# Page copies behind the adapter rows, an earlier x, a new order of the linear layers, and two last units written out by hand

## The chip, the core and the metric

The kernel runs on one core of one Trainium2 chip. The metric is the device time of one execution in microseconds (us); lower is better. Engines: PE (TensorE, matmuls and transposes), DVE (VectorE), ACT (ScalarE), POOL (GpSimd) and SP (SyncE, which only issues DMAs). ACT and POOL issue DMAs too; a row marked SPq or ACTq is the engine's queue issuing one.

## What is computed

Four layers, each added to its input x, 8 sequences of 128 tokens, 512 wide, in float32:

```python
x = x + (x @ W0.T + b0 + lora(x, A0[ids0], B0[ids0]))      # rank 16, one adapter per sequence
x = x + (x @ W1.T + b1 + 2.0 * lora(x, A1[ids1], B1[ids1]))
delta = lora_B @ lora_A * 0.5
x = x + x @ (quantised(W2 + delta) + delta).T               # 8-entry codebook, scales by group of 128
q, k, v = x @ Wq.T, x @ Wk.T, x @ Wv.T                      # 32 query heads, 8 key heads, 128 wide
q, k = rope(rmsnorm(q) * qw), rope(rmsnorm(k) * kw)
k_all = concat(k_cache[block_table], k); v_all = concat(v_cache[block_table], v)   # 16 pages of 32 keys + 128
x = x + softmax(q @ k_all.T / sqrt(128) + mask) @ v_all @ Wo.T
```

## The kernel before

All engines run lists of steps written out by hand, one list per engine, joined by semaphores; no scheduler moves anything. Each float32 operand is kept as a high and a low part, and `three` (L859 to L861) makes a product out of three matmuls. High parts are ACT copies (`..._high`, L527), low parts DVE or POOL subtractions (`..._low`, L1185 on DVE).

**Linear layers**, x transposed, in six groups g of four 128-row chunks o: g = 0, 1 are layer 0 for the two halves of the tokens, 2, 3 layer 1, 4, 5 layer 2. `first_chunks(c)` is group 0 by quarters c of x and W0 as they land. `chunk(g, o)` is a base product of 12 matmuls, `hidden(g)` the adapters' first product, `adapter(g, o)` the second one added in. `adapters(layer)` turns the gathered adapter rows; POOL gathers them by two indirect DMAs (L355 and L357). `lora_delta(k)` makes a quarter of delta. Two banks (pq, pkv) are handed round in a fixed order (D0 to D3, TA0, H0, H1, TA1, H2, H3, WT0 to WT3): each waits until the one ahead of it has been copied out. DVE masks the hidden values by the sequence's own adapter (`hidden_mask`, L1301), and quantises W2 in quarters k: `own_indicators`, `sum_jumps`, `quantised`, `scaled(k)` (L1358), with comparisons `thresholds(k)` on POOL. `weff(k)` (L937) on PE turns the result, `weff_high(k)`, `weff_low(k)` split it. Groups 4 and 5 need it.

**Attention**, in 64 units u = (key head, sequence), software-pipelined over periods j: in a period PE projects unit j + 1 (`project_kv`, `project_q`), scores unit j (`score(j, h)` for 4 query heads), turns and applies the probabilities of unit j - 1 (`turn_probs(u, n)`, `attend(u, n)`, n = 0 to 4) and multiplies unit j - 2 by Wo (`output(u, h)`, which `add(u, h)` adds on DVE, L1475). Periods 0 and 1 are written out, mixed with the last chunks of the linear layers and with `turn_rows(b)`, which turns x back. `w0_high(n)` (ACT) and `w0_low(n)` (POOL, L333) split the first head's weights; `first_high`, `last_high`, `first_low`, `last_low` split the last layer's x.

**SyncE's list.** It loads x, W1, W2 and the small inputs, then copies the 128 pages of the key and value cache into sequence order, one DMA each (`copy_page`, L50 and L51), 16 pages for each sequence: sequences 0 to 3 ahead of the attention, the others in periods 0 to 5, between the loads of x (L255), masks (L261) and weights (L267). It also stores the split x of each sequence (`x_store`, L244), those of sequences 4 to 7 in period 1, when `last_low(1, 3)` on DVE has made the last part. ACT issues the loads of a unit's keys and values (`k_load(u)`, L56, `v_load(u)`, L62), which wait for all 16 pages of their sequence:

```python
            def k_load(u):
                if there(u):
                    if u < B:
                        act.wait_ge(S[f"pages{u}"], 16 * NPP)
                    wait(act, "k_lo", u)
                    load_keys(act, u, kv_batch, k_raw).then_inc(S["ld_k"], 16)
```

## Time and profile before

| | us |
|---|---|
| median of 3 runs (1198.55 to 1200.86) | 1200.44 |
| the profiled execution's own time | 1200.27 |
| its span, first to last instruction | 1198.5 |
| PE busy | 1173.6 |
| DVE busy | 976.6 |
| ACT busy | 829.0 |
| POOL busy | 562.5 |

The profiled execution's time is 1.77 us more than its span, and within the range of the runs. PE's busy time is modelled at the ends of matmuls; what tells is where PE rests and what ended the rest. A PE rest outside the steady periods shortens the kernel only if whatever ended it comes sooner too.

### The profile page before, as it was taken

The page shows a single profiled execution, that of the slowest core. Times are in us where ns is not written, and L with a number is a line of the kernel's source. Part 1 is how long each engine was busy: PE and PEld are TensorE (multiplying, and loading weights), DVE is VectorE, ACT ScalarE, POOL GpSimd, SP SyncE. Part 2 cuts the span into 40 slices and gives each one's busy share as a digit, 9 for nine tenths or more (in the row PEclk, how much of TensorE's full clock was granted, in tenths as well). Part 3 has the DMA queues.
Part 4 walks back from the last instruction along what each step waited for, and adds up shares of the span by engine and source line. Part 5 has one row for each costly group of instructions (what it writes and reads, how often), then busy time and mean ns, then how long its engine had stood idle before and what let it go on. Part 6 is the DMA issues. An engine that isn't in the chain of part 4 may idle for free.

```text
span 1198.5 us, 22283 instructions
## 1 busy us (share of the span) xinstructions
PE 1173.6 (98%) x6848; PEld 1030.4 (86%) x6848; DVE 976.6 (81%) x2023; ACT 829.0 (69%) x2257; POOL 562.5 (47%) x658
## 2 busy tenths in 40 slices
PE   6999999999999999999999999999999999999997
PEld 4877888888888888888888888888888888888886
DVE  6795687788888888888888888888888888888886
ACT  4235876677777777777777777777777777777674
POOL 3996344444544444444444445444454444543330
PEclk8999999999999999999999999999999999999999
DMA  8868998533333433334332343323333233332410
GB/s 296 298 202 238 257 291 284 149 110 100 104 77 107 110 98 103 78 109 111 97 104 77 110 111 94 105 77 111 110 93 102 82 110 109 94 99 72 107 45 36
DMA packets 209544, 151.87 MB, mean 127 GB/s; under 512 B 139705, under 2 KB 178890, under 8 KB 207378
## 3 DMA queue, kind: packets, MB, share of 16 engines
q1 hardware_dynamic: 42514, 114.52, 28.9%
q10 hardware_dynamic: 166464, 34.61, 14.0%
q0 software_dynamic: 448, 1.32, 0.3%
q8 instruction: 56, 0.92, 0.3%
q14 instruction: 62, 0.51, 0.1%
HBM read 144.11 MB, written 39.86 MB: 153 GB/s over the span
## 4 chain that ended last, share of the span: by engine, by line
PE 86%; SPq 5%; DVE 2%; issue 2%; DMA 2%; ACT 1%; POOL 0%; ACTq 0%; DVEq 0%
PE pt L1025 11%; PE sc L859 6%; PE sc L860 6%; PE sc L861 6%; PE py L859 6%; PE py L861 6%; PE py L860 6%; PE pq L861 5%; PE pq L859 5%; PE pq L860 5%; PE po L859 5%; PE po L861 5%; PE po L860 5%; SPq L51 2%; PE pkv L861 2%; PE pkv L860 2%
## 5 line engine op out<-in xcount | busy, mean ns | idle before, releaser
L527 ACT ACTIVATE ph<-pt 128x512 fp32r<-128x512 f32 x320 | 190.1, 594 | 101.4 <-PE py L861 69.7
L1185 DVE TENSOR_TENSOR pl<-pt,ph 128x512 fp32r<-128x512 f32 x320 | 218.5, 684 | 45.7 <-ACT ph L527 45.5
L1475 DVE SCALAR_TENSOR_TENSOR acc<-po,inv_total,acc 128x512 f32<-128x512 f32 x253 | 189.5, 749 | 17.4 <-issue 16.8
L859 PE MATMUL sc<-kh,qh 128*128 128x320 f32 x512 | 163.8, 320 | 2.3 <-DVE mx L1400 1.8
L425 POOL TENSOR_SCALAR k_mean<-sums 128x1 f32<-128x1 f32 x64 | 12.2, 191 | 317.5 <-ACT squares L634 317.4
L860 PE MATMUL sc<-kl,qh 128*128 128x320 f32 x512 | 158.7, 310 | 0.0
L861 PE MATMUL sc<-kh,ql 128*128 128x320 f32 x512 | 158.2, 309 | 0.0
L1400 DVE CUSTOM_DVE_ANT_0 w_first<-sc,mask_u 128x640 f32<-128x640 f32 x128 | 104.6, 817 | 48.4 <-PE sc L861 47.5
L1400 DVE CUSTOM_DVE_ANT_0 probs<-sc,mask_u 128x640 f32<-128x640 f32 x128 | 104.6, 817 | 48.2 <-PE sc L861 47.3
L681 ACT ACTIVATE w_first<-w_first,shift,q_scale 128x640 f32<-128x640 f32 x128 | 118.2, 923 | 4.3
L681 ACT ACTIVATE probs<-probs,shift,q_scale 128x640 f32<-128x640 f32 x128 | 118.2, 923 | 4.2
L446 POOL TENSOR_TENSOR w_first<-w_first 128x512 f32<-128x512 f32 x64 | 83.4, 1303 | 80.3 <-DVE w_first L1416 80.2
L457 POOL TENSOR_TENSOR vl<-v_raw,vh 128x512 fp32r<-128x512 f32 x64 | 83.5, 1304 | 79.4 <-ACT vh L527 79.4
L859 PE MATMUL pq<-w_half,x_unit 128*128 128x512 f32 x256 | 111.1, 434 | 0.4 <-DVE ql L1185 0.4
L451 POOL TENSOR_TENSOR kl<-k_raw,kh 128x512 fp32r<-128x512 f32 x64 | 83.3, 1301 | 48.9 <-ACT kh L527 48.9
L859 PE MATMUL py<-ph,vh 128*128 128x512 f32 x256 | 106.1, 414 | 0.0
L859 PE MATMUL po<-w_half,oh 128*128 128x512 f32 x253 | 104.8, 414 | 0.7 <-DVE ol L1185 0.7
L859 PEld LDWEIGHTS sc<-kh,qh 128*128 128x128 f32 x512 | 96.6, 189 | 8.4 <-DVE mx L1400 2.6
L860 PEld LDWEIGHTS sc<-kl,qh 128*128 128x128 f32 x512 | 96.7, 189 | 5.3
L861 PE MATMUL pq<-w_half,x_unit 128*128 128x512 f32 x256 | 100.8, 394 | 0.0
L464 POOL TENSOR_TENSOR w_half<-w_raw_u,w_half 128x640 fp32r<-128x640 f32 x56 | 88.7, 1584 | 25.0 <-ACT w_half L527 25.0
L861 PE MATMUL py<-ph,vl 128*128 128x512 f32 x256 | 100.3, 392 | 0.0
(279 smaller groups left out, 3326.1 us busy)
## 6 DMA issues: line engine op xcount, KB each, us to landing
kv_batch<-in_pages SPq DMA_DIRECT2D x128, 256.0 KB, 4.0
x_unit<-x_parts SPq DMA_DIRECT2D x62, 512.0 KB, 4.4
w_raw_u<-in_w_units SPq DMA_DIRECT2D x56, 320.0 KB, 4.9
k_raw<-kv_batch ACTq DMA_DIRECT2D x64, 256.0 KB, 3.6
v_raw<-kv_batch ACTq DMA_DIRECT2D x64, 256.0 KB, 2.8
mask_u<-mask_rows SPq DMA_DIRECT2D x64, 256.0 KB, 3.3
x_parts<-parts SPq DMA_DIRECT2D x6, 512.0 KB, 5.6
w_first<-in_w_units SPq DMA_DIRECT2D x1, 2560.0 KB, 10.9
```

The lines of the kernel that those rows point to most:

```text
L446: pool.tensor_tensor(qr[:, :, :], q1[:, :, :], q2[:, :, :], ALU.add).then_inc(S["q_roped"], 1)
L457: pool.tensor_tensor(vl[:, u % 2, :, :], v_raw[:, :, :], vh[:, u % 2, :, :], ALU.subtract)\
L464: pool.tensor_tensor(w[:, 1, w_cols(n)], w_raw_u[:, :], w[:, 0, w_cols(n)], ALU.subtract)\
L527: return act.activation(dst, src, ACT.Copy, **kw)
L681: act.activation(probs[p][:, h, :], probs[p][:, h, :], ACT.Exp, bias=shift[:, p, h:h + 1], scale=q_scale[:, p, h:h + 1], accum_out=total[: ...
L859: pe.matmul(bank, hi, mhi, start=first, stop=False)
L860: pe.matmul(bank, hi, mlo, start=False, stop=False)
L861: return pe.matmul(bank, lo, mhi, start=False, stop=last)
L1025: mm = pe.transpose(pt[:, k % 2, h * T:(h + 1) * T], probs[u % 2][:, h, n * P:(n + 1) * P], ident[:, :])
L1185: return dve.tensor_tensor(dst, src, hi, ALU.subtract)
L1400: dve.tensor_tensor_reduce(out=probs[p][:, h, :].rearrange("p (s k) -> p s k", s=2), in0=sc[:, :, 0:KH], in1=mask_u[:, p, :].rearrange("p ...
L1475: dve.scalar_tensor_tensor(out=acc[:, u % B, :], in0=out_bank(u, h)[:, :], scalar=inv_total[:, u % 2, h:h + 1], in1=acc[:, u % B, :], op0= ...
```

## The change

1. SyncE issues all four quarters of x ahead of the ids and the codebook, and `pages_of(0)` waits until the first layer's adapter rows have landed (`ld_adapt0`).
2. All five engines' lists are re-ordered from the start to the end of period 1. POOL takes `normalise(1)` ahead of the second gather. The steady loop of periods is the same.
3. The loop stops two periods early and the last two units are written out. Units 62 and 63 get banks of their own for their output products, and unit 63's o goes into the q tiles that unit 62 has left (`o_parts`), so that its copy no longer waits for unit 62's products.

```diff
-        last_banks = [sc[:, 0, :], sc[:, 1, :], pq, po]
+        last_banks = {UNITS - 2: [po, sc[:, 0, :], sc[:, 1, :], pq], UNITS - 1: [pkv, pt[:, 0, :], pt[:, 1, :], po]}
...
-            return last_banks[h] if u == UNITS - 1 else po
+            return last_banks[u][h] if u >= UNITS - 2 else po
+        def o_parts(u):
+            return (qh[:, u % 2 - 1, :], ql[:, u % 2 - 1, :]) if u == UNITS - 1 else (oh[:, :], ol[:, :])
...
                 sp.dma_start(xs[:, c, 0:HALF], x_t[c * P:(c + 1) * P, 0:HALF]).then_inc(S[f"ld_x0{c}"], 16)
-                if c == 1:
-                    sp.dma_start(ids_i[:, 0, :], ids0.partition_broadcast(P)).then_inc(S["ld_ids"], 16)
-                    sp.dma_start(ids_i[:, 1, :], ids1.partition_broadcast(P)).then_inc(S["ld_ids"], 16)
-                if c == 3:
-                    sp.dma_start(cb_raw[:, :], codebook.partition_broadcast(P)).then_inc(S["ld_cb"], 16)
+            sp.dma_start(ids_i[:, 0, :], ids0.partition_broadcast(P)).then_inc(S["ld_ids"], 16)
...
             sp.wait_ge(S["ld_table"], 16)
+            sp.wait_ge(S["ld_adapt0"], 32)
             pages_of(0)
...
                     wait(act, "attended", KT * (u + 1))
-                    wait(act, "wo_done", REP * u)
-                    copy(oh[:, :], py[:, :]).then_inc(S["o_hi"], 1)
+                    if u < UNITS - 1:
+                        wait(act, "wo_done", REP * u)
+                    copy(o_parts(u)[0], py[:, :]).then_inc(S["o_hi"], 1)
...
             x_high(2)
-            x_high(3)
             delta_half(0)
-            w0_in_high(2)
             x1_high(0)
-            x1_high(1)
             delta_half(1)
...
+            o_low(v)
+            p_low(u, 0)
+            p_low(u, 1)
+            add(v, 0)
+            p_low(u, 2)
+            p_low(u, 3)
+            p_low(u, 4)
+            add(v, 1)
+            o_low(u)
+            add(v, 2)
+            add(v, 3)
+            for h in range(REP):
+                add(u, h)
```

On PE, early in the first layer, `lora_delta(0)` to `lora_delta(3)` are the four products `<-la,lbt`, and the twelve products `<-parts,w02_split` between them are `first_chunks(1)`. Before:

```order
L876 MATMUL pq<-la,lbt 128x512
L876 MATMUL pkv<-la,lbt 128x512
L859 MATMUL sc<-parts,w02_split 128x512
L860 MATMUL sc<-parts,w02_split 128x512
L861 MATMUL sc<-parts,w02_split 128x512
```

and now:

```order
L887 MATMUL pq<-la,lbt 128x512
L887 MATMUL pkv<-la,lbt 128x512
L887 MATMUL pq<-la,lbt 128x512
L870 MATMUL sc<-parts,w02_split 128x512
L871 MATMUL sc<-parts,w02_split 128x512
L872 MATMUL sc<-parts,w02_split 128x512
```

The third product, `lora_delta(2)`, has moved ahead of the twelve. It waits for `delta_half(1)` on ACT.

On DVE, at the end of the quantisation, `delta<-pkv,scale,delta` is `scaled(3)` and `w02_split<-pq,w02_split` is a `weff_low`. Before:

```order
L1351 TENSOR_TENSOR pkv<-pkv,acc 128x512 x2
L1358 SCALAR_TENSOR_TENSOR delta<-pkv,scale,delta 128x128 x4
L1185 TENSOR_TENSOR w02_split<-pq,w02_split 128x4x128
L1313 SCALAR_TENSOR_TENSOR parts<-sc,bias,parts 128x512 x2
L1313 SCALAR_TENSOR_TENSOR parts<-pt,bias,parts 128x512 x2
```

and now:

```order
L1383 TENSOR_TENSOR pkv<-pkv,acc 128x512 x2
L1217 TENSOR_TENSOR w02_split<-pq,w02_split 128x4x128
L1390 SCALAR_TENSOR_TENSOR delta<-pkv,scale,delta 128x128 x4
L1345 SCALAR_TENSOR_TENSOR parts<-sc,bias,parts 128x512
L1217 TENSOR_TENSOR w02_split<-pq,w02_split 128x4x128
```

`weff_low(2)` has moved ahead of `scaled(3)`, and `weff_low(3)` ahead of three of the four `rows_low(3, o)`.

On ACT, in period 0, `acc<-po` with `parts<-po` is `last_high(1, 3)`, the copies that the last `x_store` of the second half needs; `squares,sums<-pq` is `q_squares(1)`, `probs0` the softmax of unit 0. Before:

```order
L527 ACTIVATE acc<-po 128x4x128
L527 ACTIVATE parts<-po 128x512
L604 ACTIVATE squares,sums<-pq 128x128 x4
L527 ACTIVATE shift<-mx,q_neg 128x1
L681 ACT_TABLE_LOAD
L681 ACTIVATE probs0,total<-probs0,shift,q_scale 128x640
L527 ACTIVATE qh<-pq 128x512
```

and now:

```order
L609 ACTIVATE squares,sums<-pq 128x128 x4
L532 ACTIVATE shift<-mx,q_neg 128x1
L687 ACT_TABLE_LOAD
L687 ACTIVATE probs0,total<-probs0,shift,q_scale 128x640
L532 ACTIVATE qh<-pq 128x512
L532 ACTIVATE shift<-mx,q_neg 128x1
L687 ACTIVATE probs0,total<-probs0,shift,q_scale 128x640
L532 ACTIVATE vh<-v_raw 128x512
L532 ACTIVATE acc<-po 128x4x128
L532 ACTIVATE parts<-po 128x512
L639 ACTIVATE squares,sums<-pkv 128x128
L532 ACTIVATE vnh<-pkv 128x128
```

`last_high(1, 3)` has moved behind two softmaxes and `v_high(1)`; DVE's `last_low(1, 3)` now also stands behind `v_new_low(2)`, which needs the last row here.

## Rows read from the trace of the kernel before

**Rows 1.** Windows: stretch, length, busy PE, PEld, DVE, ACT, POOL, clock, DMA, GB/s

```profile
19.50:21.00 1.50, 0.00 (x0) 0.00 (x0) 1.50 (x4) 1.50 (x4) 0.00 (x0) 1.00 1.14 333
21.00:22.50 1.50, 0.00 (x0) 0.00 (x0) 1.50 (x3) 0.29 (x1) 0.00 (x0) 0.52 1.11 431
300.00:1150.00 850.00, 850.00 (x5098) 755.85 (x5098) 710.83 (x1479) 622.40 (x1730) 386.55 (x455) 1.00 0.35 98
```

**Rows 2.** The chain that ended last: start, duration, what

```profile
15.60 7.29 DMA acc<-in_bm,row_i
...
134.21 0.62 SPq L244
...
212.87 4.58 DMA kv_batch<-in_pages
```

**Rows 3.** Waits from 180 to 222 us, ACT: us in total, times, longest

```profile
ACT shift L527 <- DMA kv_batch<-in_pages: 3.8, 1, 3.8
```

**Rows 4.** Timeline of PE, rest ahead of a row in brackets

```profile
17.68 1.02 PE L876 MATMUL pkv<-la,lbt 64*128 64x512 f32 x2
23.03 1.09 PE L882 MATMUL pq<-ident,acc 128*128 128x128 f32 x4 [4.33 <-DMA acc<-in_bm,row_i]
...
28.52 0.40 PE L859 MATMUL pq<-parts,ah 128*128 128x512 f32 x1
...
96.44 0.66 PE L937 MATMUL pq<-ident,delta 128*128 128x128 f32 x4 [1.62 <-DVE w_split L1185]
...
122.15 0.38 PE L859 MATMUL sc<-kh,qh 128*128 128x320 f32 x1 [0.42 <-ACT acc L527]
...
219.28 1.09 PE L1025 MATMUL pt<-ident,w_first 128*128 128x128 f32 x8 [1.51 <-ACT w_first L681]
```

**Rows 5.** Timeline of SyncE's queue: the four stores; a period's twelve page copies

```profile
134.21 5.52 SPq L244 DMA_DIRECT2D x_parts<-parts  x4
...
199.13 14.23 SPq L51 DMA_DIRECT2D kv_batch<-in_pages  x12
```

**Rows 6.** Timeline of DVE, rest ahead of a row in brackets

```profile
12.40 0.16 DVE L1198 CAST bat_f<-bat_i 128x8 f32<-128x8 int32 x1
...
18.85 0.29 DVE L1263 TENSOR_TENSOR w_raw<-w_raw,ident 128x128 f32<-128x128 f32 x1
...
19.66 3.09 DVE L1185 TENSOR_TENSOR parts<-xs,parts 128x512 fp32r<-128x512 f32 x5
...
31.47 0.69 DVE L1301 SCALAR_TENSOR_TENSOR hid<-pq,own 128x512 f32<-128x512 f32 x1 [1.52 <-PE pq L861]
...
54.43 0.75 DVE L1313 SCALAR_TENSOR_TENSOR parts<-py,bias,parts 128x512 fp32r<-128x512 f32 x1 [1.64 <-ACT parts L567]
...
94.65 1.13 DVE L1358 SCALAR_TENSOR_TENSOR delta<-pkv,scale,delta 128x128 f32<-128x128 f32 x4
```

**Rows 7.** Timeline of ACT

```profile
14.56 1.15 ACT L527 ACTIVATE parts<-xs 128x512 fp32r<-128x512 f32 x2 [0.42 <-DMA xs<-in_x_t]
...
128.95 1.28 ACT L681 ACT_TABLE_LOAD   x1
```

**Rows 8.** DMA to landing: layer 1's second gather; w1; x's quarters

```profile
acc<-in_bm,row_i POOLq DMA_INDIRECT x1, 6.1
...
w_raw<-in_w_t SPq DMA_DIRECT2D x1, 1024.0 KB, 13.0
...
DMA to landing us min/median/max: 3.7/6.6/8.5
```

**Rows 9.** Timeline of POOL: three of the seven `w0_low`

```profile
92.62 5.42 POOL L333 TENSOR_TENSOR w_half<-w_first,w_half 128x768 fp32r<-128x768 f32 x3 [1.08 <-ACT w_half L527]
```

**Rows 10.** Timeline of ACT's queue: `v_load(1)`, issued behind `k_load(1)`

```profile
112.71 2.72 ACTq L62 DMA_DIRECT2D v_raw<-kv_batch  x1
```

**Rows 11.** Timeline of DVE at the end: last `o_low`, last `add`

```profile
1190.98 0.69 DVE L1185 TENSOR_TENSOR ol<-py,oh 128x512 fp32r<-128x512 f32 x1 [0.93 <-ACT oh L527]
...
1195.36 0.75 DVE L1475 SCALAR_TENSOR_TENSOR acc<-po,inv_total,acc 128x512 f32<-128x512 f32 x1
```

More of the change, by code:

```diff
@@ L802, in _ @@
             last_high(1, 1)
+            new_k_high(1)
             last_high(1, 2)
-            v_load(2)
-            new_k_high(1)
             k_load(2)
-            last_high(1, 3)
             q_squares(1)
@@ L811, in _ @@
             softmax(0, 1)
+            v_high(1)
+            last_high(1, 3)
             k_squares(2)
+            v_new_high(2)
             softmax(0, 2)
             softmax(0, 3)
-            v_new_high(2)
+            p_high(0, 0)
             k_high(2)
+            q_squares(2)
+            p_high(0, 1)
+            new_k_high(2)
+            v_load(2)
             rows_out(4)
-            p_high(0, 0)
+            p_high(0, 2)
             softmax(1, 0)
-            p_high(0, 1)
+            q_high(2)
+            p_high(0, 3)
+            rows_out(5)
             softmax(1, 1)
-            new_k_high(2)
-            p_high(0, 2)
-            rows_out(5)
-            q_squares(2)
             rows_out(6)
-            p_high(0, 3)
+            k_load(3)
             softmax(1, 2)
+            p_high(0, 4)
             rows_out(7)
-            q_high(2)
-            p_high(0, 4)
-            k_load(3)
             softmax(1, 3)
-            for j in range(2, PERIODS):
+            for j in range(2, PERIODS - 2):
                 k_squares(j + 1)
@@ L854, in _ @@
                 softmax(j, 3)
+            v, u = UNITS - 2, UNITS - 1
+            o_high(v)
+            for n in range(KT):
+                p_high(u, n)
+            o_high(u)
         @block.tensor
@@ L1075, in _ @@
             adapter(0, 3)
+            hidden(1)
             chunk(1, 0)
             chunk(1, 1)
+            adapters(1)
+            chunk(1, 2)
             adapter(1, 0)
-            chunk(1, 2)
-            adapters(1)
             adapter(1, 1)
@@ L1087, in _ @@
             chunk(2, 1)
+            hidden(3)
             chunk(2, 2)
+            adapter(2, 0)
             chunk(2, 3)
-            hidden(3)
-            adapter(2, 0)
             adapter(2, 1)
@@ L1098, in _ @@
             weff(1)
+            chunk(3, 2)
             adapter(3, 0)
-            chunk(3, 2)
+            weff(2)
             adapter(3, 1)
@@ L1111, in _ @@
             chunk(5, 0)
+            chunk(5, 1)
             project_kv(0)
@@ L1180, in _ @@
                 output(j - 2, 3)
+            v, u = UNITS - 2, UNITS - 1
+            attend(v, 4)
+            turn_probs(u, 0)
+            turn_probs(u, 1)
+            output(v, 0)
+            attend(u, 0)
+            turn_probs(u, 2)
+            attend(u, 1)
+            turn_probs(u, 3)
+            turn_probs(u, 4)
+            attend(u, 2)
+            output(v, 1)
+            attend(u, 3)
+            attend(u, 4)
+            output(v, 2)
+            output(v, 3)
+            for h in range(REP):
+                output(u, h)
         @block.vector
@@ L1599, in _ @@
             inverse(1)
-            for j in range(2, PERIODS):
+            for j in range(2, PERIODS - 2):
                 mask_max(j, 0)
```

235 lines of the change are left out of this document (120 added, 115 removed).

## The prediction

> **What bounds the kernel now.** I read the totals first. PE is busy 98% of the span, and from 300 to 1150 us it never rests [rows 1]; only its rests outside that stretch can be won. Then the chain that ended last: it runs over the adapter rows' DMA, DVE, and then 79 us of SyncE issuing page copies, from the first `x_store` of `for b in range(B // 2, B)` at 134.21 to the last copy at 212.87, whose landing 4.58 us later, at 217.45, lets ACT issue `k_load(7)` [rows 2]. The table of waits says what that costs: ACT stood 3.8 us before that copy, and PE rested 1.51 us at `turn_probs(5, 0)`, at 219.28 [rows 3, 4]. After that PE has no rest again before the last two periods, so whatever is won before 217 counts only as far as SyncE's chain is released sooner. Twelve copies, a period's share, take 14.23 us of SyncE [rows 5]; with the x, w and mask loads between them that is nearly PE's period: SyncE can't catch up.
>
> So the question has four parts: when does DVE get through the linear layers, when does `score(0, 0)` start, when is the first of the four stores released, and what does the tail give. Times are from the span's start.
>
> **Head, to the mask of `hidden(0)`.** Before: PE ends `lora_delta(3)` at 18.70 and rests 4.33 us, until the adapter rows have landed at 22.89; `adapters(0)` starts at 23.03, `hidden(0)` at 28.52, DVE's mask of it (L1301) at 31.47 [rows 2, 4, 6]. Four transposes and 12 matmuls took 5.5 us there; at the full clock they are 3.2 (0.45, and 2.75 at 0.23 each, the distance at which `hidden(0)` itself runs), so 2.3 went to the low clock. The granted clock was full in 19.5 to 21.0 and 0.52, the lower of its two levels (1.2 and 2.4 GHz), in 21.0 to 22.5 [rows 1].
> After: DVE makes the low half of w0's first quarter ahead of x's, and PE starts some 0.45 us sooner. But `lora_delta(2)` stands ahead of `first_chunks(1)` and needs `delta_half(1)`, which now stands behind `x1_high(0)`; ACT's first copy of x's second half ran at 14.56 [rows 7]. So PE rests from 13.35 to about 15.7, then runs D2 (0.95), 12 matmuls (2.8) and D3 (0.95), to 20.5, and `adapters(0)` also waits for D3's copy, 21.2. The ids stand behind all quarters of x, the last of which took 8.5 us, to 11.8 [rows 8]; `adapter_rows` and `codes`, 6.45 us long (12.40 to 18.85), then end at 18.35. The POOL gather starts at 14.2 whatever the ids do, behind POOL's `scales()`.
> The gate on the page copies: in the first layer the second gather took 7.3 us, in the second layer 6.1 [rows 8]. Bounds for the first, freed of page copies: 6.1 (landing 21.7) and 7.3 (22.9). The 1 MB of w1 was in flight beside it anyway, until 21.0. I take 22.0. That leaves DVE last: from 18.35 it has ten 512-wide ops (0.61 each), five identity adds (0.21) and a reciprocal (0.2) before `adapter_a_low(0)` is done, 7.35 us, 25.7 [rows 6]. PE is there at 22.1 + 3.2 = 25.3 if its clock stays up; I take it that it does, its two rests (2.3 and about 1.6 us) being shorter than the 4.33. So `hidden(0)` at 25.7, and 2.95 later, as before, the mask: 28.65.
>
> **DVE, mask to `scaled(3)`.** Before 31.47 to 95.78, 64.3 us, of it 3.94 in four rests (0.18, 0.70, 1.42, and the last 1.64) [rows 6]: 60.4 of work. The new order puts into this stretch `mask_values` (1.8), one more `w1_low` (0.6) and `weff_low(2)` (0.6), and takes out `adapter_b_low(0)` (0.6): 62.8, plus two rests of 0.65 where DVE waits for ACT's copy of `hid`. PE is ahead of DVE all along (it reaches `weff(3)` near 90), so I add no other. `scaled(3)` ends at 92.75. Before, `weff(3)` waited for `weff_low(2)` behind it, until 96.44 [rows 4]; now it starts at 92.8, 3.65 sooner.
>
> **To `score(0, 0)`.** From `weff(3)`, W: ACT copies W^T (+1.2), first weight copy ends +2.0. All seven `w0_high` are behind it now, where three ran ahead of it before; POOL's seven `w0_low` cost six times 1.82 and 1.27 [rows 9]: +14.3. `normal(0)` 1.4, rope of k and q on DVE 2.65, `q_sum(0)` 1.45, then `k_low(0)` 1.3: +21.1. Only then ACT may issue `k_load(1)`, and `v_load(1)` behind it: the v load issued right behind a k load, at 112.71, held ACT's queue 2.72 us and ended 3.2 us after that k load began at 112.25 [rows 10]; I take the 3.2, the room coming free by time: +24.3. Four copies of 0.5 and PE's start: +26.5, so 119.3, against 122.15 before [rows 4]. The 3.65 is now 2.85. Meanwhile PE, which has `chunk(5, 1)` done early, rests about 1 us at `turn_k(0)`; that is hidden in this.
>
> **To the first store.** Before 12.06 us after `score(0, 0)` (122.15 to 134.21). After, `last_low(1, 3)` needs `last_high(1, 3)` and `v_new_high(2)`, which are behind `softmax(0, 1)` and `v_high(1)` on ACT. From the start of `score(0, 0)`: q projected +4.1, rope_q +5.4, then ACT: squares 1.05, first softmax with its table load (1.28) 2.56, `q_high` 0.5, softmax 1.23, `v_high` 0.5, two copies 0.96, squares and v copy 0.42 = 7.2 [rows 7]; DVE 0.9, SyncE 0.05: +13.6. That is 132.9 instead of 134.21: **1.3 us sooner**. SyncE itself is there in time: its start is 6.7 us later (22.0 for 15.3), it reaches the stores of batches 0 and 1 at about 105.8, and is 2 to 3 us early at this one. What follows on SyncE is the same list of issues, so `turn_probs(5, 0)` comes 1.3 us sooner too. PE itself would be there earlier: it had 1.51 us in hand.
>
> **Tail.** Before, the last `o_low` starts at 1190.98 and then four adds, 0.86 apart, the last at 1195.36 [rows 11]. After, the three banks of unit 62 let PE run ahead, and the last `o_low` can start at 1189.9 (`attend(63, 4)` begins at 1188.3 instead of 1189.36), but `add(62, 2)` and `add(62, 3)` now stand behind it: six adds, from 1190.55, last start 1194.85: **0.5 us sooner**. DVE ends the kernel, PE's 1 us is not paid out.
>
> **Sum.** The profiled execution took 1200.27 for a span of 1198.5; the median of the runs is 1200.44, 0.17 more. 1200.27 - 1.3 - 0.5 = **1198.5**.
>
> **Rivals.**
> A, faster: SyncE's chain shrinks. The four stores held it 5.52 us, the first of them 0.62 [rows 2, 5]; four times 0.62 is 2.5. The bound is then PE's own arrival, which has the 1.51 and about 0.5 of its own (2.85 less some 2.3 that the new order of units 0 to 2 costs it at `turn_q(1)`, `score(1, 0)` and `turn_rows(5)`): 1200.27 - 2.0 - 0.5 = 1197.8; with a DVE stretch 1 us shorter than my sum, 1197.
> B, the gate does nothing: the gather lands at 22.9 as before. `hidden(0)` is then at 23.03 + 3.2 = 26.25, 0.55 later: 1199.05. For it: w1 was on the way till 21.0 and the second layer's gather had 6.1 us beside page copies. By the Trainium skill (DMA: Bandwidth & Descriptors, Queues, rings and completion order) an engine takes turns between queue rows and serves one row in ring order; page copies queued on SyncE's row behind w1 would then take no turns from the gather. By that rule the time is B's; the trace doesn't contradict it.
> C, the clock: PE's new rest at 13.35 is 2.3 us long, and before the clock was seen low from 21.0 on, with PE stopped since 18.70 [rows 1, 4]. If it is low in `first_chunks(1)`, that costs the 2.3 us seen for 12 matmuls: D3's copy is done at 23.5, `hidden(0)` starts at 26.7, 1.0 later: 1199.5.
> D, slower than before: the clock is low there and in `first_chunks(2)`, as before. Then `hidden(0)` starts at 29.0 and the mask at 31.95, later than before, `weff(3)` is at 96.1 and the first store at 136.2, 2.0 late, since the new orders of ACT and POOL cost 0.8 up to `score(0, 0)` and 1.5 behind it: 1200.27 + 2.0 - 0.5 = 1201.8. It decides from a mask later than 30.4. A v load that holds ACT for its full 2.7 adds 1.6 to any case.
>
> **How the numbers follow.** My case 0.40 (1197.5 to 1199.3), A 0.28, B 0.12, C 0.12, D 0.08. The likeliest gives 1198.5. Range 1196.3 to 1201.0: down to A with its shorter DVE stretch and with some of the 2.3 us not lost, up to C with a longer load, short of D. 0.2% of the median is 2.4 us, about what a measurement of this kernel can tell. Below 1198.04: most of A and a third of my case, 0.40. Above 1202.84: D with its longer load, 0.06. Between: 0.54.
>
> **What would show it.** PE: a rest of about 2.3 us near 13.4 and 1.6 before `adapters(0)`; clock full in 21 to 28. DVE's first `hid` near 28.65. `weff(3)` near 92.8. `score(0, 0)` near 119.3. First store of batches 4 to 7 near 132.9, last page copy near 211.6, and still a rest of PE of 1 us or more at `turn_probs(5, 0)`. Six adds in a row at the end. Wrong would be: no rest at `turn_probs(5, 0)` (the chain moved elsewhere), or one that grew by over 1 us (SyncE late).

## The result: slower, and the prediction missed it

| | median, us | runs | against before, 95% interval |
|---|---|---|---|
| before | 1200.65 | 4 (1198.55 to 1202.26) | |
| changed kernel | 1205.1 | 4 (1204.63 to 1206.86) | 1.0038 (1.0025 to 1.0050) |

The forecast was 1198.5 (1196.3 to 1201.0), with 0.06 on slower. The profiled execution of the changed kernel took 1206.86, for a span of 1205.1; against the profiled one of before (1200.27, span 1198.5) that is 6.6 us, more than the 4.5 between the medians: it was the longest of the four. What follows on single rows explains this one pair of executions; sizes of causes come from the timed runs further down.

**Where the 6.6 us arose.** A step that both kernels run in the same place tells how far PE is. `project_kv(1)` starts at 116.86 before and 116.91 after: no difference, so in this pair the new head and the new linear layers gained nothing by then. `project_kv(2)` starts 6.07 us later than before (135.61, 129.54), `project_kv(3)` 7.42 us later (153.57, 146.15), and at the first `output` of unit 62 it is still 6.95. The loss lies between 117 and 154 us. The chain of the changed kernel there, followed back from `score(0, 0)` (start, duration, what):

```profile
114.05 1.30 POOL w_first L451
115.34 1.25 POOL kl L456
...
116.67 6.75 DMA k_raw<-kv_batch
...
123.45 0.63 ACT kh L532
124.08 0.49 ACT acc L532
...
124.71 0.60 PE sc L870
```

ACT's cast of the keys, with the rest ahead of it in brackets:

```profile
123.45 0.63 ACT L532 ACTIVATE kh<-k_raw 128x512 fp32r<-128x512 f32 x1 [2.30 <-DMA k_raw<-kv_batch]
```

POOL does `q_sum(0)` and then `k_low(0)`; only then ACT may issue `k_load(1)`, at 116.67. Its keys take 6.75 us; ACT's list has `k_high(1)`, which needs them, one step ahead of `rows_out(3)`, and `score(0, 0)` needs that copy's bank. These two stand in the same order in the kernel before. Before, the same load went out at 112.25 and PE rested 0.42 us here [rows 4, 10]. PE's rows after, the rest ahead of each in brackets:

```profile
95.92 0.63 PE L950 MATMUL pq<-ident,delta 128*128 128x128 f32 x4 [0.78 <-DVE delta L1390]
124.71 0.60 PE L870 MATMUL sc<-kh,qh 128*128 128x320 f32 x1 [2.94 <-ACT acc L532]
134.24 0.66 PE L1004 MATMUL pq<-ident,w_first 128*128 128x128 f32 x4 [1.91 <-POOL w_first L451]
226.23 1.09 PE L1038 MATMUL pt<-ident,w_first 128*128 128x128 f32 x8 [0.40 <-ACT w_first L687]
```

And two windows of the same kernel (stretch, length, busy PE, PEld, DVE, ACT, POOL, granted clock, DMA share, GB/s):

```profile
18.60:21.60 3.00, 3.00 (x8) 2.40 (x8) 2.75 (x10) 2.88 (x6) 0.00 (x0) 0.52 0.92 323
124.70:131.30 6.60, 6.59 (x20) 5.50 (x21) 1.77 (x6) 2.38 (x6) 1.50 (x3) 0.55 0.71 213
```

After the rest of 2.94 us the clock was at its lower level (1.2 GHz) for most of 6.6 us: that work is 3.6 us long at full clock, so about 3.0 went. Rest 2.5 longer than before, clock 3.0, the wait at `turn_q(1)` for POOL's `q_sum(1)` 1.9, less 0.2 for the other rests of this stretch (1.62 before, 1.43 after): 7.2 of the 7.42 seen. The same low clock shows in the upper window, `first_chunks(1)`, behind the head's rest.

The late keys are no accident of this execution, their size is. Four other profiles have the same start of the attention (runs 2, 10, 15 and 16 below): ACT issues `k_load(1)` 20.7 to 20.8 us behind `weff(3)`, `score(0, 0)` starts 27.4 to 27.7 behind it (28.8 here), and PE rests 1.53 to 1.79 us ahead of it, with the clock full behind the rest.

**The rest of the profile after.** Head, in PE's and DVE's rows:

```profile
17.30 1.38 PE L887 MATMUL pq<-la,lbt 64*128 64x512 f32 x2 [3.42 <-ACT delta L532]
24.69 0.66 PE L893 MATMUL pq<-ident,acc 128*128 128x128 f32 x4 [0.69 <-ACT delta L532]
28.30 0.47 PE L870 MATMUL pq<-parts,ah 128*128 128x512 f32 x1 [0.21 <-DVE al L1217]
```

```profile
13.41 0.17 DVE L1230 CAST bat_f<-bat_i 128x8 f32<-128x8 int32 x1 [2.00 <-DMA ids_i<-in_ids]
31.34 0.69 DVE L1333 SCALAR_TENSOR_TENSOR hid<-pq,own 128x512 f32<-128x512 f32 x1 [0.27 <-PE pq L872]
94.66 1.12 DVE L1390 SCALAR_TENSOR_TENSOR delta<-pkv,scale,delta 128x128 f32<-128x128 f32 x4
```

The first mask came at 31.34, where it had been at 31.47 [rows 6]; `weff(3)` 0.5 us sooner than before. SyncE's queue, the four stores and the last twelve pages, to be held against [rows 5]:

```profile
141.09 4.26 SPq L249 DMA_DIRECT2D x_parts<-parts  x4
...
205.57 14.81 SPq L51 DMA_DIRECT2D kv_batch<-in_pages  x12
```

All of it runs 6.4 to 6.9 us later; but so does PE, and its rest at `turn_probs(5, 0)` shrank from 1.51 to 0.40 us. The tail, last `o_low` and last `add` [rows 11]:

```profile
1197.04 0.69 DVE L1217 TENSOR_TENSOR ql<-py,qh 128x512 fp32r<-128x512 f32 x1 [1.04 <-ACT qh L532]
...
1201.94 0.75 DVE L1507 SCALAR_TENSOR_TENSOR acc<-po,inv_total,acc 128x512 f32<-128x512 f32 x1
```

From the wait ahead of `output(62, ...)` (1182.11 before, 1189.06 after) to the end of the last add it is 14.00 us before and 13.63 after: 0.4 us won.

### The profile page after: what moved, and what is told of

It reads as the page before. It is cut to its first block, busy times and chain, and to the rows that moved or that the text cites. A ratio compares the mean times of both kernels' runs of the same rounds, so it can differ in the third digit from the quotient of the medians.

```text
span 1205.1 us, 22283 instructions
## 1 busy us (share of the span) xinstructions
PE 1177.3 (98%) x6848; PEld 1031.5 (86%) x6848; DVE 977.3 (81%) x2023; ACT 830.7 (69%) x2257; POOL 564.5 (47%) x658
## 4 chain that ended last, share of the span: by engine, by line
PE 87%; DVE 5%; DMA 3%; POOL 1%; ACT 1%; issue 1%; SPq 0%; ACTq 0%; DVEq 0%
PE pt L1038 11%; PE sc L870 6%; PE sc L871 6%; PE sc L872 6%; PE py L870 6%; PE py L872 6%; PE py L871 6%; PE pq L870 5%; PE pq L872 5%; PE pq L871 5%; PE po L870 5%; PE po L872 5%; PE po L871 5%; PE pkv L872 2%; PE pkv L871 2%; PE pkv L870 2%
## 5 line engine op out<-in xcount | busy, mean ns | idle before, releaser
L870 PE MATMUL pq<-w_half,x_unit 128*128 128x512 f32 x256 | 111.9, 437 | 0.0
L872 PE MATMUL pq<-w_half,x_unit 128*128 128x512 f32 x256 | 101.5, 397 | 0.0
L871 PE MATMUL pq<-w_half,x_unit 128*128 128x512 f32 x256 | 100.9, 394 | 0.0
```

Source lines behind the costliest of these rows:

```text
L870: pe.matmul(bank, hi, mhi, start=first, stop=False)
L871: pe.matmul(bank, hi, mlo, start=False, stop=False)
L872: return pe.matmul(bank, lo, mhi, start=False, stop=last)
```

## The experiments

Each was timed in five rounds beside runs of the kernel before on the same chip. The ratio stands against those; medians of different groups of runs drift by some tenths, so differences are read from ratios. 0.001 is 1.2 us. By their two intervals, the difference of two ratios is uncertain by 0.0013 to 0.0018, that is 1.6 to 2.2 us.

| | kernel | median | ratio (95%) |
|---|---|---|---|
| 1 | changed, attention's start of before | 1201.83 | 1.0014 (1.0001 to 1.0027) |
| 2 | before, new start alone | 1205.71 | 1.0040 (1.0025 to 1.0055) |
| 3 | changed, keys of period 1 loaded sooner | 1203.38 | 1.0023 (1.0011 to 1.0034) |
| 4 | before, new tail alone | 1200.47 | 0.9997 (0.9985 to 1.0009) |
| 5 | before, gate alone | 1203.04 | 1.0010 (1.0001 to 1.0020) |
| 6 | 1 without the gate | 1201.68 | 1.0005 (0.9996 to 1.0013) |
| 7 | 6 with SyncE's old load order | 1199.19 | 0.9983 (0.9971 to 0.9994) |
| 8 | 3 with `turn_q(1)` moved back | 1202.83 | 1.0015 (1.0006 to 1.0023) |
| 9 | 7 with the gate | 1202.01 | 1.0011 (1.0001 to 1.0022) |
| 10 | 7 with the new start | 1202.39 | 1.0009 (0.9999 to 1.0019) |
| 11 | before, new load order alone | 1200.1 | 0.9993 (0.9984 to 1.0002) |
| 12 | 7, values of periods 1 and 2 later | 1198.93 | 0.9980 (0.9970 to 0.9990) |
| 13 | 12, `k_load` behind the last softmax | 1198.26 | 0.9973 (0.9963 to 0.9982) |
| 14 | 6, `x_low(2)` ahead of the ids | 1200.43 | 0.9998 (0.9987 to 1.0008) |
| 15 | changed, without the gate | 1203.15 | 1.0020 (1.0011 to 1.0029) |
| 16 | changed, SyncE's old load order | 1202.76 | 1.0012 (1.0000 to 1.0024) |
| 17 | 13, `lora_delta(2)` moved back | 1198.57 | 0.9987 (0.9978 to 0.9996) |
| 18 | 13, `k_high` behind `q_squares` | 1278.69 | 1.0660 (1.0645 to 1.0675) |

### The attention's start

Runs 1 and 2 exchange, on the four computing engines, the stretch between the last chunks of the linear layers and the loop over the periods; nothing else. For run 1 on ScalarE, for example (+ is the run's line, here and below):

```diff
+k_high(0)
+v_high(0)
 rows_out(0)
-v_high(0)
-k_high(0)
+k_load(1)
+v_load(1)
 new_k_high(0)
...
```

> The changed kernel with one part undone: from chunk(5,0) on TensorE, from the last rows_high(3,3) on ScalarE, from first_low(0) on VectorE and from normal(0) on GpSimd, the order up to the loop over the periods is that of before. The new head, the gate on the page copies, the new order of the linear layers and the new tail stay. Theory T (the loss lies in the new order of the attention's start: ScalarE's cast of the keys of period 1 stands ahead of the row copy that score(0, 0) needs, and the load of these keys is issued 4.4 us later than before, at 116.67 and not 112.25): score(0, 0) starts at about 121.7 with less than 0.5 us of rest, the clock stays full, project_kv(3) comes 7 us sooner than after, and the time is that of before less the tail's 0.4: 1200.2 (1199.6 to 1201.2). Rival H (the late adapter rows, gather and page copies of the new head cost it): 1204 to 1205 as in the changed kernel.

> The kernel before with one part of the change alone: the new order of the attention's start (the same stretch on the four engines as in the run above), with the head, the linear layers, the loads and the tail of before. Theory T: PE rests 2 to 3 us before score(0, 0), the clock falls, and the time is 1205.5 (1204 to 1207). Rival H: as before, 1200.6. A third way, both halves are needed (the new start was made for a head whose weff(3) comes at another time): between 1201 and 1203.

1201.83 and 1205.71: the new start is worth +0.0040 put on the kernel before, and 0.0024 taken off the changed one. Theory T holds as to the place of the loss, though 1.6 us stay with run 1 that it had not foreseen. The rival H alone can't be: run 2 has the old head. What T said of run 2's profile came only in part: PE rested 1.65 us and the clock did not fall. That execution was the shortest of its seven (1202.98, mean clock 0.997). Of the four near 1206 three had a mean clock of 0.995 and one 0.996, but another at 0.997 took 1204.32. That fits a price of the clock that comes on top in some executions and not in others; these had no profile, so it is not shown.

Run 3:

```diff
 # GpSimd
+k_low(0)
 q_sum(0)
-k_low(0)
 # ScalarE
 v_new_high(0)
+k_high(0)
 ...
 rows_out(0)
+k_load(1)
 v_high(0)
-k_high(0)
 ...
 rows_out(1)
-k_load(1)
```

> The changed kernel with the keys of period 1 loaded sooner and nothing else: ScalarE does k_high(0) right behind v_new_high(0) and issues k_load(1) right behind rows_out(0), and GpSimd does k_low(0) ahead of q_sum(0). Theory T in its narrow form (the late load of k_raw is what makes PE rest): k_load(1) is issued at about 113, its keys are there by 119, score(0, 0) starts at about 122.2, the clock stays full, and the time is 1199.5 to 1201. Rival P (the loss is in TensorE's own new order, turn_k(1) and turn_q(1) with less work ahead of them): PE rests as long at turn_k(1) or turn_q(1) instead, and the time stays above 1203.5.

1203.38, between the two, 0.0015 under the changed kernel, which is not quite clear of the noise. The narrow theory is right about its place: `k_load(1)` went out at 113.67, PE did not rest before `score(0, 0)` at 122.66. But `project_kv(3)` started at 148.89, 2.7 us later than before, with waits of 1.9 at `turn_q(1)` and 1.0 at a score, and 0.7 at `turn_k(0)` before that: rival P has the rest. Run 8 took the first of these away:

```diff
 # TensorE
 score(0, 1)
-turn_q(1)
 score(0, 2)
+turn_q(1)
```

> The changed kernel with the keys of period 1 loaded sooner (as in the third run) and, on TensorE, turn_q(1) behind score(0, 2) and not ahead of it, where it waited 1.9 us for GpSimd's q_sum(1). Theory P (what the early keys did not give back lies in TensorE's new places of turn_k and turn_q): score(0, 2) fills the wait, TensorE reaches project_kv(3) 1 to 1.5 us sooner (147.5 to 148), 1202.0. Rival M (score(0, 2) then waits for the mask of score(0, 0) instead, and the wait only moves): 1203.4, unchanged.

1202.83 (0.0008 less than run 3, with overlapping intervals): in the profile the 1.9 turned into waits of two scores for DVE's mask maxima, 2.11 and 1.02 us, as rival M has it. What of the new PE order costs the remaining 2 us stays open.

### The tail, the gate and the load order

> The kernel before with the new tail alone (the last two units written out, their banks, and the last unit's oh and ol in qh and ql). The two traces make the tail 0.4 us shorter (from the last wait at the attend parts of unit 62 to the last add, 14.00 us before and 13.63 after), the prediction had 0.5: 1200.2, a ratio of 0.9996. Rival: the last copies of the outputs end it and the tail gives nothing, 1200.6.

1200.47, ratio 0.9997: this can't be told from no change; the 0.4 us are seen in the traces only.

Run 5 adds the one line of the gate to the kernel before.

```diff
+            sp.wait_ge(S["ld_adapt0"], 32)
             pages_of(0)
```

> The kernel before with the gate alone: SyncE waits for the adapter rows ahead of the page copies of batch 0. In the traces the gather takes as long with the gate as without: issued at 16.50 and landed about 23.6 after, 15.60 and about 22.7 before. Theory T (the gate buys nothing and costs nothing measurable): the page copies start at 22 to 23 and not at 15.3, SyncE is 2 to 7 us later up to the stores of batches 4 to 7, which wait for other work anyway; 1200.8 (1200.2 to 1201.5). Rival G (the gate is what makes the new head and linear layers slower than the old ones, through the later page copies): 1201.8 or more. Rival of the prediction (the gather lands sooner without the copies beside it): adapters(0) at 22 or sooner, 1199.5.

Runs 6 and 15 take it out again (run 9 puts it into run 7):

> The kernel of the first run (the changed kernel with the attention's start of before) without the gate on the page copies. Theory T: as that run, 1201.8 (1201.2 to 1202.4), since the gate is worth nothing. Rival G: the gate is what is left of the loss, 1200.4, the time of the kernel before with the new tail.

First a correction of the text on run 5: it has the gather take as long with the gate as without, and the landing at 23.6 is not right. The view of the DMAs has the second gather itself at 6.1 us after (16.49 to 22.58) and 7.3 before:

```profile
acc<-in_bm,row_i POOLq DMA_INDIRECT x1, 6.1
```

With the gate it took 6.1 to 6.3 us in six profiles (after, runs 1, 3, 5, 8, 16) and 6.8 in run 9. Without it, it took 6.1 to 6.4 in six (runs 6, 11, 12, 14, 15, 17), 6.6 to 7.3 in four (runs 10, 2 and 18, before) and 7.7 to 7.8 in three (runs 7, 4, 13). Between kernels that differ in the gate alone, the profiles have 0 to 1.1 us in its favour. Its price is elsewhere: +0.0010 alone (run 5), +0.0028 between runs 7 and 9, +0.0018 between the changed kernel and run 15, +0.0009 between runs 6 and 1. All four point to a loss, of 2 us on average; the last is not clear of noise by itself. Theory T ("costs nothing measurable") falls. Run 5's profile, SyncE's queue:

```profile
22.94 20.06 SPq L51 DMA_DIRECT2D kv_batch<-in_pages  x16
...
65.81 40.12 SPq L51 DMA_DIRECT2D kv_batch<-in_pages  x32
...
119.10 14.82 SPq L51 DMA_DIRECT2D kv_batch<-in_pages  x12
...
135.07 6.86 SPq L244 DMA_DIRECT2D x_parts<-parts  x4
...
143.02 4.90 SPq L51 DMA_DIRECT2D kv_batch<-in_pages  x4
```

and ACT's:

```profile
110.85 0.37 ACTq L56 DMA_DIRECT2D k_raw<-kv_batch  x1
111.31 4.00 ACTq L62 DMA_DIRECT2D v_raw<-kv_batch  x1
```

`weff(3)` came 1.4 us sooner than before, at 95.00. But the pages of period 0 start at 119.10 where they started at 115.93, and the four stores of period 1, issued at 135.07, are held until 141.9, 22.8 us behind those pages' start. Before it was 23.8 (115.93 to 139.73), in run 7 23.2, in run 9 22.9 and in run 12 23.2: here the stores end when the queue has worked off the pages ahead of them, whenever they are issued. That is how a late page copy at 23 us returns at 220. PE's row at `turn_probs(5, 0)` in run 5, and the window behind it:

```profile
221.05 1.65 PE L1026 MATMUL pt<-ident,w_first 128*128 128x128 f32 x8 [2.40 <-ACT w_first L682]
```

```profile
221.30:224.90 3.60, 3.60 (x14) 3.11 (x13) 3.44 (x9) 3.57 (x9) 3.31 (x4) 0.53 0.39 65
```

The rest was 2.40 us, against 1.51 before, and behind it the clock was low for 3.6 us, which is 1.7 us more (an estimate: 3.6 times 1 - 0.53). Run 9 has the same, a rest of 2.38 us and a low clock behind it; in run 7, without the gate, the rest was 2.26 and the clock stayed full. And in run 5 the v load held ACT 4.00 us, not 2.72 [rows 10], so that the time won at `weff(3)` was gone at `score(0, 0)`, at 122.44.

None of this is to be seen in the changed kernel itself, where the gate costs 0.0018: the v load held ACT 1.33 us, the stores held SyncE 4.26, and the rest at `turn_probs(5, 0)` was 0.40. Its profile and run 15's differ by 1.1 us in the rest at `score(0, 0)` (2.94 and 1.79) and by the clock behind it, and they are the longest and the shortest execution of their kernels, so how the gate costs time there stays open. One profile can mislead here: run 6, without the gate, rested 2.51 us at `score(0, 0)` with a low clock behind it, and run 1, with it, 0.49.

Run 7 puts SyncE's first loads back in the order of before:

```diff
             for c in range(C):
                 sp.dma_start(xs[:, c, 0:HALF], ...)
+                if c == 1:
+                    ... ids_i, twice
+                if c == 3:
+                    ... cb_raw
-            ... ids_i, twice, and cb_raw
```

> The kernel of the run above with SyncE's first loads also in the order of before (the ids behind x's second quarter, the codebook behind the fourth). What is left of the change is the new order of the head and the linear layers on the four engines, and the tail. Theory T2 (the new issue order makes the ids late, so the adapter rows start at 13.4 and not 12.4 and the codes and the gather follow): adapter_rows at about 12.4, the first hidden mask 1 us sooner, 1200.4 to 1201. Rival (the new order of TensorE, with lora_delta(2) waiting 2.6 to 3.4 us for x's second half and the clock low behind it, costs it): the mask stays at 31.3 or later and the time at 1201.5.

1199.19, ratio 0.9983: faster than both kernels, and faster than either theory had it. Its profile (PE, then SyncE):

```profile
93.06 0.63 PE L951 MATMUL pq<-ident,delta 128*128 128x128 f32 x4 [0.97 <-DVE delta L1391]
119.77 0.38 PE L871 MATMUL sc<-kh,qh 128*128 128x320 f32 x1 [1.31 <-ACT acc L533]
217.33 1.09 PE L1039 MATMUL pt<-ident,w_first 128*128 128x128 f32 x8 [2.26 <-ACT w_first L688]
```

```profile
131.82 4.97 SPq L249 DMA_DIRECT2D x_parts<-parts  x4
```

These are the prediction's milestones to within 1.1 us: `weff(3)` forecast at 92.8, `score(0, 0)` at 119.3, the stores at 132.9, a rest of 1 us or more at `turn_probs(5, 0)`. Part of that is luck. The second and third were computed for the new start of the attention, and run 7 has the old one. And `weff(3)` is one execution's: the five profiles with this head, this load order and no gate (runs 10, 7, 12, 13 and 18) have it at 91.86, 93.06, 93.49, 95.68 and 96.30, 94.1 on average. The three with the old head instead (before, runs 4 and 2) have 96.44, 96.31 and 95.49, 96.1 on average. So in the profiles the new head and linear layers gain about 2 us, and not the 3.65 computed for them. Run 10 shows what the rest hangs on: of all twenty profiles it is the only one in which the clock stayed full through the head, and its first mask came at 28.73, where 28.65 was forecast.

```profile
16.00:23.00 7.00, 5.68 (x22) 3.31 (x23) 5.87 (x16) 4.87 (x10) 0.50 (x1) 1.00 1.11 390
```

```profile
28.73 0.69 DVE L1334 SCALAR_TENSOR_TENSOR hid<-pq,own 128x512 f32<-128x512 f32 x1 [0.23 <-PE pq L873]
```

What does the load order do to it? The ids' time from issue to landing, in the changed kernel and in run 7 (where they were also issued a microsecond sooner):

```profile
ids_i<-in_ids SPq DMA_DIRECT2D x2, 4.0 KB, 9.4
```

```profile
ids_i<-in_ids SPq DMA_DIRECT2D x2, 4.0 KB, 7.1
```

`adapter_rows` then starts at 13.41 instead of 10.78. The ids took 9.4 us behind 1 MB of x and 7.1 behind half of it. The Trainium skill (DMA: Bandwidth & Descriptors, Queues, rings and completion order) says that each DMA engine takes the descriptors of one ring in their order. By that, 4 KB issued behind 1 MB on the same queue wait for it; the two times agree.

> The kernel before with the new order of SyncE's first loads alone (all four quarters of x, then the ids and the codebook). Theory T2 (the ids land later than in the old order and push the adapter rows, the gather and the codes back): adapter_rows 1 to 2 us later, the gather issued at 16.3 and not 15.6, adapters(0) at 24 and not 23.0, weff(3) 1 to 2 us later, 1202 (1201.3 to 1203). Rival (x's quarters land sooner and TensorE starts sooner by the 0.3 us seen in the trace after, and nothing is lost): 1200.7.

Beside the old head the same load order costs nothing (0.9993, as the rival had it), although the ids landed late there too (13.02). DVE's old list did `x_low(2)` ahead of the ids' wait, and PE then waited for the gather anyway. Run 14 tried that cause on run 6:

```diff
 # VectorE
+x_low(2)
+w0_eye(3)
 adapter_rows()
 codes()
-x_low(2)
 ...
-w0_eye(3)
```

> The kernel of the sixth run (new order of SyncE's first loads, no gate, old start of the attention; 1201.7) with x_low(2) and w0_eye(3) ahead of adapter_rows on VectorE, as in the kernel before. Theory X (with the new load order the ids are 1 to 2 us late, and the new list of VectorE has x_low(2) and x1_low(0) behind the wait for them, which the old list has not): TensorE's second first_chunks and lora_delta come sooner, the first hidden mask at about 30 and not 31.0, weff(3) 1 us sooner, 1200.6. Rival R (what is late is the gather of the adapter rows or x's second half, both of which this edit leaves as they are): 1201.7.

1200.43, ratio 0.9998 against 1.0005: in the direction of theory X, but the intervals overlap, and the profiled execution had a rest of 3.74 us at `lora_delta(2)`, a low clock behind it and the mask at 32.74, none of what X forecast. Undecided. Between runs 6 and 7 the load order is worth 0.0022, between the changed kernel and run 16 0.0026, between runs 9 and 1 0.0003; the first two are clear of noise, the last is not.

> The kernel of the seventh run (new order of the head and the linear layers, new tail, SyncE's loads and the attention's start of before; 1199.2) with the gate on the page copies. What the fifth run's trace shows of the gate: the gather lands 1 us sooner (adapters(0) at 22.03 and not 23.03) and weff(3) comes at 95.00 and not 96.44, but the page copies of batches 1 to 3 run until 106, and the v load of period 1 holds ScalarE 4.00 us and not 2.72, so that score(0, 0) comes no sooner. Theory G (the gate gives its gain back at the v load): weff(3) at 92, score(0, 0) at 119.8 or later, SyncE's stores of batches 4 to 7 and all page copies behind them 1 to 2 us later, 1200.5 to 1201. Rival (with SyncE's old order the gate is a gain): 1198.5.

> The changed kernel without the gate and with SyncE's loads in the order of before; of the change stay the new order of the head and the linear layers, the new start of the attention and the new tail. Against the seventh run it has the new start in place of the old. Theory T (the new start costs by itself, by the keys of period 1 loaded behind k_low(0) and q_sum(0), whatever the head does): TensorE rests 1.5 us or more before score(0, 0) and 1.9 us before turn_q(1), 1203 to 1204. Rival (the new start is good where weff(3) comes sooner and the pages are not late): 1199 or less.

1202.01 and 1202.39: both rivals fall (the theories were 1 us under the first and 0.6 over the second). The gate and the new start each cost what is left of the good head by themselves, 0.0028 and 0.0026. In run 9 the v load held ACT 4.47 us, and the pages of period 0 began at 118.71, where in run 7 they began at 113.60.

> The changed kernel without the gate on the page copies, and nothing else. Theory G: as beside the old start, where it was worth 0.2 to 2.8 us: the page copies end 6 us sooner at about 99, 12 pages of the first period start at 115 and not at 118.2, 1203.6 (1202.6 to 1204.6). Rival (in the changed kernel the new start ends everything and the gate is hidden): 1205.1.

> The changed kernel with SyncE's first loads in the order of before; the gate stays. Theory X: weff(3) comes 1.5 us sooner, the keys of period 1 are still late, 1203.8 (1203 to 1204.8). Rival (the load order alone was 0.6 us the better one beside the old head, and is so here): 1205.1 or more.

1203.15 and 1202.76. Within the changed kernel, too, the gate costs (1.0038 to 1.0020) and the load order costs (1.0038 to 1.0012); the first within its forecast, the second 1 us more than forecast. One path from the kernel before to the changed one, in ratios: linear layers and tail 0.9983 (run 7), new start to 1.0009 (run 10), new load order to 1.0020 (run 15), gate to 1.0038. In us: -2.0, +3.1, +1.3, +2.2. The steps are uncertain by 1.4, 1.8, 1.6 and 1.8, so that of the load order is not clear of zero on this path.

### The chain of page copies, and a faster kernel

Run 12 takes the v load out of the way; `v_high(1)`, `v_load(2)` and `v_low(1)` follow it.

```diff
 # ScalarE
 k_load(1)
-v_load(1)
 ...
 q_squares(0)
-v_high(1)
+v_load(1)
 ...
 softmax(0, 1)
+v_high(1)
```

> The kernel of the seventh run with the values of periods 1 and 2 taken later: ScalarE issues v_load(1) behind q_squares(0) and not right behind k_load(1), does v_high(1) behind softmax(0, 1) and v_load(2) behind new_k_high(2); GpSimd does v_low(1) behind q_scales(1). There the v load held ScalarE 2.79 us and v_high(1) waited 2.50 us, and score(0, 0) waited 1.31 us for the row copy behind them. Theory V (this hold is what ends the wait ahead of score(0, 0)): the load holds ScalarE 0.4 us, score(0, 0) starts at 118.4 without a rest, stores of batches 4 to 7 at 130.5, 1197.9 (1197.3 to 1198.7). Rival (the wait moves to score(0, 2), which waits for VectorE's mask, or to the page copies' chain): 1199.2.

1198.93. In the profile `score(0, 0)` no longer waits and the stores are issued at 130.52 as forecast, but:

```profile
113.77 14.83 SPq L51 DMA_DIRECT2D kv_batch<-in_pages  x12
...
130.52 6.42 SPq L249 DMA_DIRECT2D x_parts<-parts  x4
...
138.20 5.07 SPq L51 DMA_DIRECT2D kv_batch<-in_pages  x4
```

The next pages start at 138.20, in run 7 at 138.18. The 1.3 us went into the stores' hold; PE rested 2.46 at `turn_probs(5, 0)` instead of 2.26, with a low clock behind it (0.50 from 218 to 220). The rival of SyncE's chain is right, and 0.9980 against 0.9983 is no difference.

Run 13 hides the chain's end:

```diff
 # ScalarE, every period of the loop
-k_load(j + 2)
 softmax(j, 3)
+k_load(j + 2)
```

> The kernel of the twelfth run (1198.9) with one swap in ScalarE's loop over the periods: softmax(j, 3) stands ahead of k_load(j + 2) and not behind it. In that run's trace ScalarE waited 4.7 us at k_load(7) for the last page copies and TensorE rested 2.5 us at turn_probs(5, 0) for the softmax behind it. Theory K (this is the prediction's bound: only what stands behind k_load(7) on ScalarE is held by SyncE's chain): the rest at turn_probs(5, 0) is gone, the loads of the later periods come 1.1 us later into 4 to 6 us of slack, 1196.6 (1196 to 1197.3). Rival (k_squares of the next period, or the keys of period 7 themselves, are late instead): 1198.5 or more.

1198.26, ratio 0.9973: the lowest of the study, though runs 12 (0.9980) and 7 (0.9983) can't be told from it. The rest at `turn_probs(5, 0)` is gone, and another stands in period 5, `turn_q` behind ACT's cast of late keys:

```profile
214.05 0.63 PE L1005 MATMUL pq<-ident,w_first 128*128 128x128 f32 x4 [1.66 <-ACT squares L610]
```

with ACT's waits from 200 to 215 us (us in total, times, longest):

```profile
ACT w_half L533 <- DMA w_raw_u<-in_w_units: 3.3, 1, 3.3
ACT kh L533 <- DMA k_raw<-kv_batch: 2.6, 1, 2.6
```

So the bound is real, but it is the transfers themselves that are late, not only one wait for them.

Run 17 takes run 13 and moves `lora_delta(2)` back behind `first_chunks(1)`:

```diff
 # TensorE
-lora_delta(2)
 first_chunks(1)
+lora_delta(2)
```

> The kernel of the thirteenth run (1198.3) with lora_delta(2) behind first_chunks(1) on TensorE, as in the kernel before. Theory C (the new place of lora_delta(2) makes TensorE rest 1.5 to 3.4 us for x1_high(0), and the clock falls to 1.2 GHz behind it): first_chunks(1) fills the rest, its matmuls run 0.23 us apart, adapters(0) waits for the gather alone and starts at 22.5, the first hidden mask comes at 28.7, weff(3) 1 to 2 us sooner, 1197.3. Rival (the wait only moves to the gather, which lands at 22 to 23, and the clock falls there instead): 1198.3, unchanged.

1198.57, no faster than run 13, and by the ratios 0.0014 slower, which is barely clear of noise. The rest at `lora_delta(2)` went and `first_chunks(1)` ran at full speed; PE rested 2.90 us ahead of `adapters(0)` instead, at 22.43, and the mask came at 30.19. The clock was low there, from 23 to 26.8 us. The rival's place is right.

Run 18 takes run 13 and does `k_high` later in the loop:

```diff
 # ScalarE, every period of the loop
-k_high(j + 1)
 softmax(j, 1)
 ...
 q_squares(j + 1)
+k_high(j + 1)
```

> The kernel of the thirteenth run with k_high(j + 1) behind q_squares(j + 1) in ScalarE's loop over the periods. There ScalarE waited 2.6 us at k_high for keys that landed 14 us after their load was issued, beside the page copies, and TensorE rested 1.7 us at the turn_q behind q_squares. Theory K2 (the late keys have 3 us of slack before score needs them, and only what stands behind them on ScalarE is held): the rest of 1.7 us at turn_q is gone and none takes its place, 1196.8. Rival (softmax or score is late next, or w_raw_u, which ScalarE waited 3.35 us for in the same period): 1198.3.

1278.69: far off, by an omission in the expectation. ACT's and PE's waits are gone, but POOL's list has `k_low(j + 1)` last in a period, with `q_sum` of the next behind it, and the later cast pushed it back in all periods. PE's waits from 225 us on:

```profile
PE pq L1005 <- POOL w_first L452: 64.6, 57, 1.1
```

An edit for one period's late keys, made in the loop, cost each of its 62 periods 1.3 us (80.4 us between the medians). Whether the chain can be hidden at all stays open; it would have to be tried in period 5 alone.

## Why the prediction was wrong, step by step

The forecast had -1.8 us for the whole change, and +4.5 was measured. Of it the head, the linear layers and the tail make -2.0 (run 7). What the forecast lacked is the start of the attention (+3.1), the gate (+2.2) and the load order (+1.3).

- **What bounds it.** Right as far as run 7 and its descendants go: SyncE's chain decides what arrives. It did not hold for the changed kernel, where PE itself is 7 us late and the rest at `turn_probs(5, 0)` is 0.40, or none at all in the profiles of runs 2 and 15. That is the sign that the prediction had named for being wrong.
- **Head.** The mask was forecast at 28.65 and came at 31.34. Three terms were off: x's second half landed at 16.11, so PE rested 3.42 us and not 2.3; the clock fell behind that rest (rival C's mechanism, 0.52 in `first_chunks(1)`); and the ids landed at about 13.4 and not 11.8. The last one decided here: DVE was through the codes at 20.11 and not at 18.35, and `hidden(0)` waited last for DVE's `adapter_a_low(0)`. The gather, too, which was to start at 14.2 "whatever the ids do", waited 0.89 us for them and started at 15.10. That the clock would stay up was an assumption, and it failed in 19 of 20 profiles; where it held and the ids came early (run 10), mask and `weff(3)` came at 28.73 and 91.86, and the forecast had 28.65 and 92.8.
- **DVE, mask to `scaled(3)`.** Forecast 64.1 us, measured 64.4 (31.34 to 95.78). Right.
- **To `score(0, 0)`: the step that failed, with the gate's below.** The prediction had `k_load(1)` at 21.1 us behind `weff(3)`; it was 20.75. It then priced only how long ACT is held at issuing the loads, 3.2 us, and took the keys themselves as there. They took 6.75, and `k_high(1)` stands ahead of `rows_out(3)` on ACT. The v load ended at +24.1, where the step had +24.3; then ACT stood 2.30 us at `k_high(1)` for the keys. Instead of +26.5 it was +28.8, PE rested 2.94 us, and the clock was low behind the rest, which the step had not priced at all. In the four other profiles with this start it was +27.4 to +27.7, so the omission is worth about 1 us at a full clock and more where the keys come as late as here.
- **To the first store.** +13.6 forecast, +16.4 measured, of it about 3.0 the clock. In runs 2, 15 and 16, with a full clock, it was 13.8 to 13.9: the step itself was right.
- **Behind it.** "Some 2.3" for the new order of units 0 to 2 was set against PE's slack and not added. With a late `score(0, 0)` there is no slack: the 1.9 us at `turn_q(1)` count in full. They stand in all five profiles with this start (1.91 to 1.93). This is the second part of the step that failed: PE's own path through units 0 to 2 was taken to be ahead of SyncE's chain, and with the new start it is PE's path that ends last.
- **The gate.** The later start of SyncE (6.7 us forecast, 8.4 measured) was costed at nothing, with the claim that it is early at the first of the four stores. It is; but its pages are not: in runs 5 and 9 the stores' hold grew with them, and the v load held ACT 4 us and more. In the changed kernel neither grew, and its loss of 0.0018 has no cause shown. The gain to the gather was put at 0.9 us; the profiles have between nothing and 1.1. Of rival B's rule, that page copies on SyncE's row take no turns from the gather, the traces neither show nor exclude it: 6.1 to 6.8 with the gate (seven profiles), 6.1 to 7.8 without (thirteen).
- **Tail.** 0.5 forecast, 0.4 in the traces, not measurable in the times.
- **The range.** Its slower case, D, tied a loss to a late mask. The start of the attention loses 3 to 5 us with masks at 30.25 and 28.73 (runs 2 and 10), and it was no rival at all.

## What to carry to other kernels

When a load is moved, price its landing and what stands behind its first reader on the same engine, not only the hold at issue; here a cast one place ahead of the needed copy, in both kernels' in-order list, passed a 4 us later issue on to the bound engine. Moving the cast behind that copy was not tried. Time won early on one engine counts only if the DMA queue that feeds the later stages moves with it: a wait put in front of a queue that never catches up can be paid at its far end, 200 us on (runs 5 and 9). A milestone met in one profile proves little where executions of the same instructions differ by 4 us in it (`weff(3)` above). And an edit in a loop for the sake of one period can be paid in all of them.

## What the runs showed of the hardware

- The same rest does not always lower the clock. Ahead of `score(0, 0)`, 2.94 us (after) and 2.51 (run 6) had a low clock behind them, 1.53 to 1.79 (runs 2, 10, 15, 16) had not. At `turn_q(1)`, 1.91 us had it in run 10 (0.51 from 127.8 to 131.1) and the same rest in runs 2, 3, 15 and 16 had not. At `turn_probs(5, 0)`, 2.26 us (run 7) had not, 2.38, 2.40 and 2.46 (runs 9, 5, 12) had. In the head 1.01 and 1.54 us had it (runs 12 and 13, the latter at 0.56 from 17.7 to 22.6 us), and 1.75 (run 10) had not. One such stretch costs 1.7 to 3 us (an estimate from the windows shown), about the spread of one kernel's executions.
- The time that an issue of a load holds its engine depends on what the queues have before them: the v load of period 1 held ACT 0.4 to 2.3 us where other steps stood between it and the k load, 2.7 to 3.3 right behind the k load, and 4.0 to 4.5 there with the gate, the page copies being later.
- Four stores of 512 KB, issued behind twelve page copies, were released 21.8 to 24.2 us after the first of these was issued in eighteen of twenty profiles, whether they were issued at 130.5 or at 136.8. In the two that issued them latest behind the pages (run 6 and after, 21.6 and 22.9 us) it was 26.8 and 27.1. In no profile did they hold SyncE for less than 4.26 us, so stores issued more than some 18 to 20 us behind the pages come free later too.
